# Matrix convolution: every engine's loop in another sequence, other first loads, weights rounded in later passes

## The edit

- **Passes.** The order strings go; each engine's pass is written out, and the distances between the stages differ. PE now makes the energies of batch b+2 in pass b (0 and 1 before the last three convolutions, 2 and 3 behind them), turns batch b+3, and its loop begins at b = -2. DVE makes `rows_of_ci` of b+2 at the end of its pass, `residual` of b-2 in the middle, and `weight_sums` 0 and 1 before the last two maxima; three of four `turn_band` stand near the end. ACT has `conv_turned` behind the second sigmoid and the first exponentials among the energies. POOL has `average` first, and `x_beta` between `less_maximum` 2 and 3.
- **Weight rounding**: its five pieces at the end of passes 3 to 7. A `residual(NB - 2)` stands behind DVE's loop.
- **First loads**: w_pe by one DMA; the four of b_gate and w_fc are issued by ACT. 14 DMAs count for `first_in`.
- **Ahead of the loop**: `ci_diag` and `padded` are both cleared by POOL before it makes w_dyn; PE makes the first energies behind turn 0 without waiting for W_fc; the root of the second statistics chain becomes a power of -0.5 on POOL, and its reciprocal on DVE goes.

The core of the diff (the guards `if not 0 <= b < NB: return` in every step and the deleted dispatch loops are left out):

```diff
-        N_FIRST = H + 2 * HG + NG + 1
+        N_FIRST = 1 + 2 * HG + HG + 1
...
-        PE_ORDER = "E0 E1 P C0 E2 E3 T C1 C2 C3".split()
-        DVE_ORDER = "ci pr0 bt0 pr1 ro0 mx0 bt1 pr2 ro1 mx1 res pr3 ro2 mx2 scan ro3 mx3 bt2 sm0 sm1 bt3 sm2 sm3 quant".split()
-        ACT_ORDER = "cvT sig0 sig1 en0 sig2 en1 diag sig3 en2 en3 exp0 exp1 exp2 exp3 xn".split()
-        POOL_ORDER = "sub0 sub1 sub2 avg sub3 nm0 nm1 nm2 nm3 beta".split()
...
+            if r:
+                base -= 1
+                t0 = root
...
+            pool.memset(ci_diag.rearrange("p s g i j d -> p (s g i j d)"), 0.0).then_inc(diag_zero.sem, diag_zero.unit)
+            pool.memset(padded, 0.0).then_inc(pad_zero.sem, pad_zero.unit)
+            pool.memset(minus_half[:], -0.5).then_inc(rt_made.sem, rt_made.unit)
             pool.wait_ge(made2.sem, made2.at(3))
             pool.wait_ge(first_in.sem, first_in.at(N_FIRST))
...
             average(0)
-            pool.memset(padded, 0.0).then_inc(pad_zero.sem, pad_zero.unit)
-            average(1)
+            pool.wait_ge(rt_made.sem, rt_made.at(1))
+            pool.wait_ge(ln["ve"].sem, ln["ve"].at(2))
+            pool.tensor_tensor(out=std[:, FIRST_TILES:], in0=ve[:, FIRST_TILES:], in1=minus_half[:, 0:1].to_broadcast([P, NT - FIRST_TILES]), op=ALU.pow).then_inc(ln["std"].sem, ln["std"].unit)
...
+            less_maximum(0, 0)
+            less_maximum(0, 1)
             for b in range(-1, NB):
...
+                average(b + 2)
+                normal_weights(b + 1, 0)
+                normal_weights(b + 1, 1)
+                less_maximum(b + 1, 2)
+                x_beta(b)
+                less_maximum(b + 1, 3)
+                normal_weights(b + 1, 2)
+                normal_weights(b + 1, 3)
+                less_maximum(b + 2, 0)
+                less_maximum(b + 2, 1)
...
-            for h in range(H):
-                act.dma_start(w_pe[h * HD:(h + 1) * HD, :], L0_attn_W_pe).then_inc(first_in.sem, first_in.unit)
+            act.dma_start(w_pe[:], by_head).then_inc(first_in.sem, first_in.unit)
...
-            layernorm_root(act, 1, FIRST_TILES, NT)
...
+                gate(b + 1, 0)
+                energy(b + 1, 0)
+                gate(b + 1, 1)
+                conv_turned(b - 1)
...
+                gate(b + 1, 2)
+                energy(b + 1, 1)
+                gate(b + 1, 3)
+                exponentials(b + 1, 0)
+                energy(b + 1, 2)
+                exponentials(b + 1, 1)
+                energy(b + 1, 3)
+                diagonal(b + 1)
+                normalised(b + 3)
+                exponentials(b + 1, 2)
+                exponentials(b + 1, 3)
...
+            for b in range(-2, NB):
+                convolve(b, 0)
...
+                project(b - 1)
+                energy_parts(b + 2, 0)
+                energy_parts(b + 2, 1)
+                convolve(b, 1)
+                convolve(b, 2)
+                convolve(b, 3)
+                energy_parts(b + 2, 2)
+                energy_parts(b + 2, 3)
+                turn(b + 3)
...
-            nc.vector.memset(ci_diag.rearrange("p s g i j d -> p (s g i j d)"), 0.0).then_inc(diag_zero.sem, diag_zero.unit)
...
+                gated(b + 1, 0)
+                turn_band(b, 0)
+                energy_rows(b + 1, 0)
+                gated(b + 1, 1)
+                row_maximum(b + 1, 0)
+                gated(b + 1, 2)
+                energy_rows(b + 1, 1)
+                residual(b - 2)
...
+                row_maximum(b + 1, 1)
...
+                scan(b + 2)
+                gated(b + 1, 3)
+                weight_sums(b + 1, 0)
+                energy_rows(b + 1, 2)
+                weight_sums(b + 1, 1)
+                energy_rows(b + 1, 3)
+                row_maximum(b + 1, 2)
+                turn_band(b, 1)
+                row_maximum(b + 1, 3)
+                turn_band(b, 2)
+                weight_sums(b + 1, 2)
+                turn_band(b, 3)
+                weight_sums(b + 1, 3)
+                if b >= 3:
+                    weight_levels(dve, b - 3)
+                rows_of_ci(b + 2)
+            residual(NB - 2)
```

150 lines of the change are left out of this document (71 added, 79 removed).

## What the kernel has to compute

```python
def _L0_attn_ref(x, W_pe, b_pe, stt_energy, W_fc, gamma, beta):   # K = 31 taps, H = 16 heads, d = 8
    residual = x
    avg = jnp.cumsum(x, axis=1) / jnp.arange(1, l + 1)[None, :, None]
    ci = avg.reshape(b, l, H, d).transpose(0, 2, 1, 3).reshape(b * H, l, d)
    pc = ci @ W_pe + b_pe
    dyn, gate = (pc[..., :K], pc[..., K:])
    energy = stt + jax.nn.sigmoid(gate) * dyn
    w = jax.nn.softmax(energy, axis=-1)
    ...
    for kk in range(K):
        out = out + w[:, :, kk:kk + 1] * padded[:, kk:kk + l, :]
    ...
    v = conv_loc @ W_fc.T + residual          # then a layer norm with gamma and beta

x = x + _L0_attn_ref(_layernorm(x), ...)
x = x + _L0_ffn_ref(_layernorm(x), w_gate, w_up, w_down)   # fp4_quant_dequant of inputs and weights
x = x + _L1_attn_ref(_layernorm(x), ...)
x = x + _L1_ffn_ref(_layernorm(x), ...)
```

## Baseline

| | us |
|---|---|
| median of 3 runs (lowest to highest) | 1290.26 (1289.82 to 1291.92) |
| the profiled execution | 1300.14 |
| its span, first to last instruction | 1298.3 |

### One profiled run, no edit

One profiled execution on the slowest core, in us unless ns is written; L12 is line 12 of the kernel. 1 busy time (PEld: TensorE's weight loads), 2 busy tenths in 40 slices (PEclk: granted clock), 3 DMA queues, 4 the chain that ended last, 5 costly groups with the idle time before them and its releaser, 6 DMA issues.

```text
span 1298.3 us, 16860 instructions
## 1 busy us (share of the span) xinstructions
PE 1022.7 (79%) x5265; PEld 663.9 (51%) x5265; DVE 854.5 (66%) x1960; ACT 483.0 (37%) x958; POOL 413.7 (32%) x350
## 2 busy tenths in 40 slices
PE   3477766368577679999998999999988871889991
PEld 1255545334574445555556555555646541666761
DVE  7678897787996867777775777777646662423320
ACT  2655664564355632222223222222332220445451
POOL 4344454343552350000000000000005656377776
PEclk9778888779898899999999999999999995899996
DMA  2556546100000320000630000000001213656432
GB/s 76 173 183 195 170 130 209 52 0 1 1 1 1 139 92 21 20 21 16 240 127 1 17 17 24 16 24 0 17 17 42 86 51 109 139 102 137 78 44 22
DMA packets 67282, 91.29 MB, mean 70 GB/s; under 512 B 11023, under 2 KB 45169, under 8 KB 66705
## 3 DMA queue, kind: packets, MB, share of 16 engines
q1 hardware_dynamic: 53457, 81.83, 20.0%
q0 software_dynamic: 13504, 8.62, 4.7%
q10 hardware_dynamic: 256, 0.03, 0.0%
HBM read 46.51 MB, written 44.80 MB: 70 GB/s over the span
## 4 chain that ended last, share of the span: by engine, by line
PE 47%; issue 5%; DVE 5%; POOL 3%; ACT 2%; DMA 1%; POOLq 0%; another core or an unknown queue 0%; SPq 0%; ACTq 0%; DVEq 0%
PE banks L1622 43%; PE banks L1657 2%; POOL out_dram L1142 1%; POOL expert_in_scratch L1104 1%; PE banks L1677 1%; ACT arena L1437 1%; POOL powers L1118 1%; ACT arena L1425 0%; DVE arena L2309 0%; PE banks L1825 0%; DVE arena L2343 0%; DMA arena<-expert_in_scratch 0%; ACT arena L1372 0%; DVE arena L2161 0%; DMA out_dram<-arena 0%
## 5 line engine op out<-in xcount | busy, mean ns | idle before, releaser
L1622 PE MATMUL banks<-arena 128*128 128x128 f32 (+3 forms) x1480 | 380.7, 394 | 14.5 <-ACT arena L1437 10.2
L1622 PEld LDWEIGHTS banks<-arena 128*128 128x128 f32 (+1 forms) x1480 | 202.4, 189 | 89.4 <-issue 60.9
L1142 POOL DMA_INDIRECT out_dram<-arena x80 | 126.0, 1575 | 69.0 <-issue 41.0
L1474 PE MATMUL banks<-arena 128*32 128x64 f32 (+1 forms) x1024 | 76.5, 251 | 64.6 <-DVE arena L1926 64.5
L1474 PEld LDWEIGHTS banks<-arena 128*32 128x32 f32 x1024 | 73.8, 134 | 69.6 <-DVE arena L1926 67.8
L1359 ACT ACTIVATE arena<-banks 128x512 f32<-128x512 f32 x64 | 38.2, 597 | 174.8 <-PE banks L1657 174.8
L1622 PEld LDWEIGHTS banks<-ttt_proj_w,arena 128*128 128x128 f32 x512 | 67.8, 194 | 31.4 <-issue 28.7
L1100 POOL IOTA arena<- 128x32 f32 x1 | 0.2, 215 | 262.5 <-DVE ttt_val_w L2172 262.5
L2111 DVE TENSOR_TENSOR arena<-arena,banks 128x512 f32<-128x512 f32 x64 | 44.0, 688 | 50.7 <-PE banks L1622 50.5
L1104 POOL DMA_INDIRECT expert_in_scratch<-arena,put_at x64 | 62.8, 982 | 33.1 <-issue 16.9
L1622 PE MATMUL banks<-ttt_proj_w,arena 128*128 128x128 f32 x512 | 68.6, 277 | 0.0
(11 more groups left out here) (345 smaller groups left out, 2082.1 us busy)
## 6 DMA issues: line engine op xcount, KB each, us to landing
band_scratch<-arena SPq DMA_DIRECT2D x32, 512.0 KB, 3.8
arena<-band_scratch SPq DMA_DIRECT2D x128, 128.0 KB, 2.9
arena<-expert_in_scratch SPq DMA_DIRECT2D x14, 589.5 KB
expert_in_scratch<-arena SPq DMA_DIRECT2D x4, 1244.5 KB
expert_in_scratch<-arena SPq DMA_DIRECT2D x5, 982.5 KB
arena<-kT_scratch SPq DMA_DIRECT2D x16, 256.0 KB, 2.6
arena<-k_scratch SPq DMA_DIRECT2D x16, 256.0 KB, 2.6
arena<-in_L_ffn_W_dram SPq DMA_DIRECT2D x16, 256.0 KB
```

What stands on the lines that cost most here:

```text
L1142: pool.indirect_dma_start(out=out_rows_dram, out_offset=bass.IndirectOffsetOnAxis(ap=y_at[0:r, s, j:j + 1], axis=0), in_=yo[0:r, q, j % 4, ...
L1474: m = nc.tensor.matmul(bank[ACC[b % 2]][rows_, t0:t1], ci_diag[:, b % 2, g, i].rearrange("p j d -> p (j d)"), band[:, n % NBAND, BL + i * ...
L1622: return nc.tensor.matmul(out_, lhsT, rhs, start=start, stop=stop)
```

## On the chip

New time over old: 0.9691, so faster.

The changed kernel takes **1251.18 us** (median of 4 runs, 1249.36 to 1252.0) against 1290.88 for the kernel before in the same session: a ratio of 0.9691, 95% interval 0.9674 to 0.9707. The forecast was 1254, with a range of 1245 to 1265. The profiled execution took 1249.36 us, with a span of 1247.5. Before's profiled execution was 10 us above its median, and the part behind the convolution also differs between the two (1055.9 and 1044.0 us). What follows is therefore read inside the stage, up to its last residual: 203.52 us after, 242.36 before.

What follows compares the result with a forecast made beforehand. DVE bounds the convolution stage, waiting mostly for sigmoids. Start -9.7, waits -29.7, work -6.9 + 0.3, constants +6.6, waits left +6.0, tail -3.1 make -36.5 off 1290.3: 1254 us, range 1245 to 1265.

Steps and rivals of the forecast that it cites:

- Start: Up to pass 0's first product: it comes at 39.2 instead of 48.92, 9.7 us gained, bounds 5.8 and 12.
- The step with the locked TENSOR_SCALAR: First statistics chain: POOL's two clears lock DVE out, so its TENSOR_SCALAR, ready at 7.4, waits until 9.7.
- Waits of the old order: DVE's waits for sigmoid (27.1 us) and landed bands (2.6) in the passes go: 29.7 us gained.
- +6.6 constants: Pass 0: `x_beta(0)` waits for all constants and holds softmax steps, sigmoid and DVE's next product: 6.6 us lost once.
- +6.0 left: Passes: 1 us of wait left in each of six for what the walk misses, 6 us, bounds 1 and 14.
- The first save of batch 1 is behind the constants too, and lands under this same stall: SP's queue after the constants in pass 0: this save's delay hides under beta's wait, with no price of its own.
- Work of the passes: One residual, two rounding pieces and some overlap leave DVE's passes, 6.9 us gained; w_fcT adds 0.3.
- Tail: Last sum to last residual: 19.2 us instead of 22.3, band 3 ready after 10; gain 3.1, bounds 0 and 5.
- The band wait in place of the sigmoid's: Rival: DVE waits for `turn_band` 0's band in each of six passes, +10 us, 1264; chance 0.15.
- TensorE at its low level: Rival: PE's clock stays low throughout, passes take 28.9 us, the kernel slows to 1305; chance 0.03.
- No stall at the constants: Rival: constants land before beta's turn in pass 0 and passes run as walked, 1247 or 1245; chance 0.07.

Runs made afterwards that it cites:

- e4: Changed kernel with POOL's clear of `padded` put back behind average 0: 1252.13 us, ratio 0.9702.
- e8: e4 plus w_pe on its own semaphore, the sigmoid table loaded before the first gate, and POOL's credits added behind its loop, against the changed kernel: 1251.89 us.
- e5: Changed kernel with TensorE's first two energies of batch b+2 back behind all four convolutions: 1273.62 us, ratio 0.9874.
- e9: Changed kernel with the later constants in five small lots behind the loads of batches 0 to 4, beta and the weights to be rounded with a semaphore each: 1244.69 us.
- e1: Changed kernel with POOL's addition of beta (`x_beta`) called three passes later, constants issued where they were: 1251.54 us, ratio 0.9692.
- e10: Changed kernel with each DVE row maximum right behind the transposition it reads: 1256.99 us, ratio 0.9749.
- e6: Changed kernel with DVE rounding the weights in passes 1 to 5, not 3 to 7: 1256.53 us, ratio 0.9747.

## Afterwards

### Why the prediction was right, and where it was not

By its own sum, the stage should have ended 36.5 us earlier; it ended 38.8 earlier (242.36 to 203.52). The parts, with the waits and the work between the first product of pass 0 and the last sum kept apart:

| part | us gained by the sum | us gained, measured |
|---|---|---|
| start, up to the first product of pass 0 | 9.7 | 8.3 |
| DVE's waits from there to the last sum | 29.7 - 6.6 - 6.0 = 17.1 | 26.6 - 12.1 = 14.5 |
| DVE's work in the same stretch | 6.9 - 0.3 = 6.6 | 14.2 |
| tail | 3.1 | 1.8 |
| all | 36.5 | 38.8 |

- **Start: -9.7 predicted, -8.3 measured** (48.92 to 40.65). The step with the locked TENSOR_SCALAR was right to 0.1 us (wait until 9.7; it ended at 9.64), but that lock cost nothing in the end: w_dyn waited for the landing of stt until 14.05, as e4 showed. Average 0 still ended at 17.3, 0.7 before its forecast. What was too short is the way from the first matmul to the first product, taken as 4.5 us and 5.9 long (17.45 to 23.39), because the table load of 1.28 us now stands behind the energies (21.29); in e8, which loads the table earlier, it is 4.6. The rest is the shift of the second chain, which took 0.89 us instead of 0.18 beside GpSimd's subtraction. The sum had a lock for the first chain and none for the second. The power took 4.19 us (4.3 taken), and the first subtraction came at 29.64 in place of 28.4: GpSimd stood idle for 2.3 us while it added the credits, instructions that the profile does not show as busy. In e8, without them there, the gap is gone. It cost nothing here, as no sum waited for that subtraction's exponential (32.43).
- **Waits of the old order: -29.7 predicted, and read wrongly.** The 27.1 us of the earlier trace rows hold the wait that ended at 48.92, where the stretch begins:

```profile
48.92 0.75 DVE L1892 SCALAR_TENSOR_TENSOR arena<-banks,b_dyn,arena 128x512 f32<-128x512 f32 x1 [3.10 <-ACT arena L1164]
```

These 3.1 us are in the gain of the start already, so the sum took them twice. Inside the stretch it was 26.6 us of waits and 144.5 of work, not 29.7 and 141.4. What would be left was right in total: "+6.6 constants" and "+6.0 left" say 12.6 us, and measured were 6.6 + 2.8 + 2.6 + 0.5 = 12.5, or 12.1 without the 0.4 ahead of the first product. The parts were less so: 2.8 of what was left was w_fcT, which had been priced as 0.3 of work and no wait. e5 shows that TensorE's order carries most of the gain.
- **Constants: +6.6 predicted, 6.0 seen as a wait, and 5.8 to 6.7 shown by e9.** The mechanism and the size are right. The place in time was 3.6 us late (product of pass 1 at 67.39, not 63.8): save 3 of batch 0 went out at 42.62 and not at 39.6, and the last load of batch 0 was issued until 48.8. "The first save of batch 1 is behind the constants too, and lands under this same stall" was the step that mattered more than the sum shows: e1 proves it, and proves that moving beta alone is worth nothing.
- **Work of the passes: this term failed, to the kernel's advantage.** 6.6 us were to go out of the stretch, and 14.2 went (144.5 to 130.3). A pass was walked at 19.3 us by the old rows and took 18.26 (87.33 to 105.59). Two causes can be counted. In the old order all 28 maxima of the stretch stood right behind the transposition that they read, at 0.72 to 0.74 us from start to start; in the new one 26 of them don't, and the same step takes 0.60 on average: 3.4 us, and e10 shows the sign of it. And rounding work stood beside GpSimd's scalings and beta. The same instruction before and now:

```profile
98.18 1.30 DVE L632 TENSOR_SCALAR q_small<-q_small 128x72 f32<-128x72 f32 x1
```

```profile
124.61 0.20 DVE L631 TENSOR_SCALAR q_small<-q_small 128x72 f32<-128x72 f32 x1
```

Before, beta's addition ran from 98.16 to 99.42 beside it. The multiplication of the second piece took 1.58 us and now 1.30, the first step of the third 0.98 and now 0.70: 1.7 us together. The other 2.5 stay open. An estimate: before, 24 instructions of the stretch began behind a wait and now 7 do, and each such start loses the 0.08 us by which neighbours otherwise overlap, 1.4 us in all.
- **Tail: 19.2 predicted, 20.5 measured**, of which 2.4 are waits for bands 2 and 3 (band 3 was turned at 193.82, 10.8 behind the last sum, for 10). That the fourth piece hides there was right for that piece (183.05 to 186.4); e6 shows it from the other side.
- **Rivals.** The band wait in place of the sigmoid's did not appear in the changed kernel. It did in e1, but only behind the constants. TensorE at its low level did not come: the granted clock rose to 1.00 in passes 2 to 5. "No stall at the constants" gave 1247 or 1245; e9 built that case and measured 1244.69.

The forecast of 1254 is 2.8 us from the measured 1251.18, and that closeness is luck: the start was 1.4 us too good, the tail 1.3, the wait counted twice 3.1, and against them stands work that fell by 7.6 us more than was forecast.

### What to carry to other kernels

Where one engine sets the pace, price a stall by asking what waits for the same cause one queue further on. Two waits that end together can hide each other, and only taking both away shows what they cost (in the stage nothing for beta, 0.6 us for three lots with it, 5.8 for five). Give TensorE's work for the next round a place ahead of this round's long block, put something between an instruction and the one that reads its result, and put large constant loads in lots small enough that the loads everyone waits for get through between them.
